# First layer: scores of two heads at a time on half the array's rows, four banks for scores, one weighing block, another order of a row

## The chip, the cores and the metric

The kernel runs on one core of a Trainium2 chip. The core has five engines that run beside each other, each in the order of its own instructions: TensorE (PE, matmuls and transposes; PEld stands for its weight loads), VectorE (DVE), ScalarE (ACT), GpSimd (POOL) and SyncE (SP, which issues the DMAs here). They tell each other by semaphores that work is done. Results of PE land in PSUM, a memory of 128 partitions by eight banks of 512 float32 columns; everything else lies in SBUF or in DRAM. The metric is the time of one execution on the device, in microseconds, the median over runs.

## The reference

An image of 128 channels by 256 rows by 256 columns goes through two attention layers with residual adds:

```python
# layer 0: per image row i, over its 256 positions, 4 heads of 64 channels
x = x + _L0_conv_ref(_gn(x), ...)
    q = proj(wq); k = proj(wk); v = proj(wv)          # each 256 x 128 times the row
    g = sigmoid(proj(wg_w) + wg_b)
    scores = einsum('bhcij,bhcik->bhijk', q, k) * scale + bias[:, :, None, :, :]
    a = softmax(scores, axis=-1)
    o = g * einsum('bhijk,bhcik->bhcij', a, v)
    return einsum('oc,bcij->boij', wrep_w, o) + wrep_b
# layer 1: per channel, over 256 rows, 8 heads of 32 channels, the same in kind
x = x + _L1_conv_ref(_gn(x), ...)
```

Before layer 0 stand group statistics and a layer norm over the whole image.

## The kernel before

After a first pass (statistics and the bias of layer 0, up to some 330 us) layer 0 runs over 256 rows of the image, then layer 1 over 128 channels. Each engine has its own program. The helper `each_row` (L45) calls `row(b, k, prv, cur, nxt)` once per row, in blocks of four rows; the work of a row is spread over three calls. In the call for row r the projections are those of row r + 1 (`nxt`), the scores those of row r (`cur`), and the last part (weighing by v, gates, output) that of row r - 1 (`prv`). So PE's order within a call, written by hand in `row0` (PE's at L589), sets what follows what, and `row0` of ACT and DVE sets theirs.

In layer 0 a row is 128 channels by 256 positions. The inputs of the projections are split into two float16 parts, high and low, and each product of split operands is made of three matmuls (`PARTS`, L495: high by high, high by low, low by high). A row needs:

- projections of q, k, g and v: six matmuls of 128 x 256 each (`project`, L596, and L631 for v), into the banks `psJ`.
- high and low part of q and k: ACT copies the high part to float16 (L767, L769), DVE makes the low part (L945). Both lie in `qk_sb`; `qh`, `kh` tell of the high, `qe`, `ke` of the low parts.
- stacking: SP copies q and k by eight DMAs into `stacked` (L320, L325), so that the 64 channels of a head's high part and the 64 of its low part fill the 128 rows of the array.
- scores: for each head and each half t of the positions two matmuls (L539), into one of two banks `psS`, by turns.
- bias and maximum: DVE adds the bias and takes the row's extreme (L912, twice a head).
- exponentials: ACT, twice a head, each followed by a read of its sum (L743), into `p_sb`.
- turning the probabilities: PE transposes a head's 256 x 256 in four pieces (`turn_probs`, L560) into one of two banks `psT`; ACT copies them to `pT_sb` (L749).
- weighing the values: float32 matmuls of 64 columns of the array (`weigh_values`, L576), two heads at a time on its two column halves, into `psO`; in two blocks, heads 0 and 1 and heads 2 and 3. A float32 matmul stands in the trace as two instructions.
- the sums of the exponentials: DVE inverts them (L918) and spreads them (L920, into `rwide`), PE transposes these (`turn_sums`, L585), DVE multiplies them with the gates (L928).
- gates over the weighed values (L936, to `og_sb`), the copy of v (L940, to `v_sb`), the output matmul (L637) and the residual add (L977, which tells `fin`).

POOL normalises the rows to come and sums the results for layer 1's statistics.

PSUM before: banks 0 and 1 scores, 2 and 3 turned probabilities, 4 to 6 `psJ`, 7 `psO`. In `psJ` bank 4 takes q and g, bank 5 takes k and v, bank 6 the turned sums and the output.

## Time and profile before

| | us |
|---|---|
| median of 3 runs (lowest, highest) | 4812.21 (4809.03, 4817.46) |
| the profiled execution | 4804.68 |
| its span, first to last instruction | 4802.9 |
| PE busy in the span | 4579.5 (95%) |
| DVE busy | 3959.4 (82%) |
| ACT busy | 3806.7 (79%) |
| POOL busy | 2185.5 (46%) |

The span is that of one profiled execution; the durations below come from it. An engine's busy time says how full it is, not whether others wait for it: that is told by the chain that ended last, which follows the work back from the last instruction, at each step to what released it. "Idle before" is time in which an engine stood still ahead of an instruction, with what ended it.

### The profile page before, as it was taken

To read this page: it belongs to the slowest core of one execution; us is meant where nothing else is said; L and a number is where in the kernel's file an instruction comes from. 1 tells how busy PE (TensorE), PEld (TensorE's weight loads), DVE (VectorE), ACT (ScalarE), POOL (GpSimd) and SP (SyncE) were. 2 spreads that over 40 slices of the span, in tenths; PEclk is the share of its full clock that TensorE was granted. 3 is DMA by queue.
4 is the path that set the end of the run, shared out by engine and by line. 5 is a ranking of instruction groups with operands and counts; after the bars stand their busy time and mean duration, and the time that the engine had idled before them with its cause. 6 is when DMAs were issued, how large, how long until landed. Compare 5 with 4: busy or idle time off the path is not lost.

```text
span 4802.9 us, 136268 instructions
## 1 busy us (share of the span) xinstructions
PE 4579.5 (95%) x40196; PEld 3592.0 (75%) x40196; DVE 3959.4 (82%) x12015; ACT 3806.7 (79%) x11656; POOL 2185.5 (46%) x1950
## 2 busy tenths in 40 slices
PE   4549999999999999999999989999999999999999
PEld 0007777777777777777777767888888888888887
DVE  6767888888888888888888878888888888888888
ACT  3437888888888888888888868888888888888887
POOL 3005555555555555555555543333333333333333
PEclk7869999999999999999999999999999999999999
DMA  8974555555555555555545533444444444444443
GB/s 331 336 273 128 134 137 138 135 133 132 135 138 136 136 132 133 135 139 135 136 131 133 137 98 101 105 106 106 106 106 106 106 106 106 106 106 107 107 105 92
DMA packets 492432, 648.94 MB, mean 135 GB/s; under 512 B 82672, under 2 KB 319600, under 8 KB 492400
## 3 DMA queue, kind: packets, MB, share of 16 engines
q1 hardware_dynamic: 492400, 648.55, 48.9%
q8 instruction: 16, 0.26, 0.0%
...
## 4 chain that ended last, share of the span: by engine, by line
PE 92%; DMA 3%; SPq 2%; DVE 1%; issue 1%; ACT 1%; POOL 0%; POOLq 0%; DVEq 0%; ACTq 0%
PE ps L560 18%; PE ps L576 16%; PE ps L599 11%; PE ps L655 10%; PE ps L539 10%; PE ps L550 5%; PE ps L637 5%; PE ps L585 4%; PE ps L631 3%; PE ps L703 3%; PE ps L691 3%; DMA abuf<-in_ln_b_dram 1%; DMA p_sb<-in_ln_b_dram 1%; PE ps L507 1%; PE ps L665 1%
## 5 line engine op out<-in xcount | busy, mean ns | idle before, releaser
L743 ACT ACTIVATE p_sb<-ps,nmax 128x256 f32<-128x256 f32 x4096 | 1922.9, 481 | 496.7 <-DVE nmax L912 483.7
L912 DVE CUSTOM_DVE_ANT_0 ps<-ps,nbias 128x256 f32<-128x256 f32 x4096 | 1654.7, 448 | 343.9 <-PE ps L550 224.6
L560 PE MATMUL ps<-ident_sb,p_sb 128*128 128x128 f32 x8192 | 1230.5, 273 | 0.4 <-ACT p_sb L743 0.4
L749 ACT ACTIVATE pT_sb<-ps 128x512 f32<-128x512 f32 x1664 | 1003.2, 603 | 123.0 <-PE ps L560 118.8
L560 PEld LDWEIGHTS ps<-ident_sb,p_sb 128*128 128x128 f32 x8192 | 960.1, 141 | 21.7 <-ACT p_sb L743 1.0
L743 ACT ACTIVATION_READ_ACCUMULATOR p_sb<-ps,nmax 128x1 f32 x4096 | 856.9, 209 | 0.0
L576 PE MATMUL ps<-pT_sb,v_sb 128*64 128x256 f32 (+1 forms) x8192 | 829.1, 388 | 0.0
L945 DVE SCALAR_TENSOR_TENSOR qk_sb<-ps,qk_sb 128x512 f16<-128x512 f32 x768 | 528.7, 688 | 200.4 <-ACT qk_sb L767 195.5
L539 PE MATMUL ps<-stacked 128*128 128x256 f16 x4096 | 618.0, 274 | 4.5 <-DMA stacked<-qk_sb 2.8
L422 POOL TENSOR_TENSOR sqr<-x 128x512 f32<-128x512 f32 x128 | 133.3, 1041 | 1004.9 <-DVE x L977 1004.9
L912 DVE DVE_READ_ACCUMULATOR2_ANT nmax<- 128x1 f32 x4096 | 577.3, 141 | 0.0
L576 PEld LDWEIGHTS ps<-pT_sb,v_sb 128*64 128x64 f32 (+1 forms) x8192 | 355.1, 122 | 246.7 <-issue 85.7
L539 PEld LDWEIGHTS ps<-stacked 128*128 128x128 f16 x4096 | 380.0, 98 | 142.0 <-ACT p_sb L743 100.5
L454 POOL TENSOR_TENSOR ya<-ya,mean_r 128x512 f32<-128x512 f32 x128 | 164.5, 1285 | 624.5 <-DMA ya<-x_dram 618.7
L460 POOL TENSOR_TENSOR sq<-ya,bo_sb 128x512 f32<-128x512 f32 x128 | 163.6, 1278 | 550.0 <-DVE sq L1019 550.0
L550 PE MATMUL ps<-stacked 128*128 128x256 f16 x2048 | 394.0, 274 | 3.9 <-ACT p_sb L743 2.9
L756 ACT ACTIVATE th_sb<-ps,gb 128x256 f32<-128x256 f32 x768 | 325.2, 483 | 17.5 <-PE ps L655 1.0
L936 DVE TENSOR_TENSOR og_sb<-ps,gr_sb 128x512 f32<-128x512 f32 x384 | 265.7, 692 | 69.2 <-PE ps L576 42.8
L507 PE MATMUL ps<-ya,wb_sb 128*32 128x512 f32 x256 | 170.0, 802 | 156.8 <-DVE ya L815 156.8
L920 DVE COPY rwide<-rinv 128x512 f32<-128x512 f32 x384 | 301.6, 786 | 13.2
L403 POOL TENSOR_TENSOR xln<-x_in,mean_r 128x512 f32<-128x512 f32 x128 | 162.9, 1272 | 294.4 <-DVE tall L903 284.2
L940 DVE COPY v_sb<-ps 128x512 f32<-128x512 f32 x384 | 265.0, 690 | 17.3 <-PE ps L631 2.2
...
## 6 DMA issues: line engine op xcount, KB each, us to landing
...
x_in<-in_x_dram SPq DMA_DIRECT2D x128, 256.0 KB, 3.1
w_in<-in_ln_w_dram SPq DMA_DIRECT2D x128, 256.0 KB, 3.4
b_in<-in_ln_b_dram SPq DMA_DIRECT2D x128, 256.0 KB, 3.6
x_dram<-x SPq DMA_DIRECT2D x128, 256.0 KB, 2.2
ya<-x_dram SPq DMA_DIRECT2D x128, 256.0 KB, 2.7
out_dram<-sq SPq DMA_DIRECT2D x128, 256.0 KB, 2.2
```

The costliest lines, as they stand in the source:

```text
L539: last = mm(psS[h % 2][:, t, :], stacked0[:, par, hh, 0, m, t * P:(t + 1) * P], stacked0[:, par, hh, 1 + a, m, :], start=(a == 0), stop=(a ...
L550: last = mm(psS[h % 2][:, t, :], stacked1[:, par, hh, 0, m, t * P:(t + 1) * P], stacked1[:, par, hh, 1, m, :], start=True, stop=True)
L560: last = nc.tensor.transpose(psT[h % 2][:, u, t * P:(t + 1) * P], p_sb[:, h % 4, t, u * P:(u + 1) * P], ident_sb[:])
L576: last = mm(psO[lo:lo + d, m, :], v_sb[:, par, u, h * d:(h + 1) * d], pT_sb[:, h, u, :], start=(u == 0), stop=(u == JT - 1), skip_group_ch ...
L599: last = mm(psJ[bank][:, m, :], w[:, a, m * P:(m + 1) * P], xr[c], start=(n == 0), stop=(n == 2))
L655: last = mm(psJ[bank][:, m, :], w[:, a, c, m * P:(m + 1) * P], xnT[:, e, c, :], start=(c + n == 0), stop=(c == MT - 1 and n == 2))
L743: nc.scalar.activation(p_sb[:, h % 4, t, :], psS[h % 2][:, t, :], ACT.Exp, bias=nmax[:, par, 2 * h + t:2 * h + t + 1], scale=-1.0, accum_o ...
L749: nc.scalar.activation(pT_sb[:, h], psT[h % 2], ACT.Copy).then_inc(S["pt"], 1)
L756: last = nc.scalar.activation(th_sb[:, par, m, :], psJ[bank][:, m, :], ACT.Tanh, bias=half_bias[:, m:m + 1], scale=0.5)
L912: last = v.tensor_tensor_reduce(psS[h % 2][:, t, :], psS[h % 2][:, t, :], nbias[:, h, t, :], 1.0, BIG, ALU.add, ALU.min, nmax[:, par, 2 * ...
L920: v.tensor_copy(rwide[:].rearrange("p t (h e) -> p t h e", h=nh), rinv[:, 0:nh * JT].rearrange("p (h t) -> p t h", t=JT).unsqueeze(3) .to_ ...
L945: v.scalar_tensor_tensor(out=dst.rearrange("p m j -> p (m j)"), in0=src.rearrange("p m j -> p (m j)"), scalar=scale, in1=high.rearrange("p ...
```

## The change

It touches layer 0 alone (in layer 1 the helpers only take their bank as an argument).

- Scores: no `stacked` in layer 0. A head's 64 channels lie on 64 partitions of `qk_sb`, so a matmul of a head uses 64 rows of the array. `scores0(r, m, par)` does heads 2m and 2m + 1 in one block, alternately on the lower and the upper rows, three matmuls (`PARTS`) for each head and half t: 24 in place of 16 in a row. The eight stacking DMAs go.
- PSUM: banks 0 to 3 scores, one for each head (`psS0`), 4 turned probabilities (`psT0`), 5 and 6 `psJ0`, 7 `psO`. Bank 5 takes q and g; bank 6 takes k, the turned sums, v and the output.
- Weighing: `weigh_values0`, all four heads in one block.
- New orders of a row on PE, ACT and DVE, with waits for the shared banks.

```diff
--- before.py
+++ after.py
+        psS0 = [ps[:, b, :].rearrange("p (t k) -> p t k", t=JT) for b in range(4)]
+        psT0 = ps[:, 4, :].rearrange("p (t j) -> p t j", t=JT)
+        psJ0 = [ps[:, b, :].rearrange("p (t j) -> p t j", t=2) for b in (5, 6)]
...
-                if nxt:
-                    par = (k + 1) % 2
-                    sp.wait_ge(S0["qe"], r + 2)
-                    for hh in range(HH0):
-                        for a in range(2):
-                            sp.dma_start(stacked0[a * D0:(a + 1) * D0, par, hh, 0],
-                                         qk_sb[hh * D0:(hh + 1) * D0, par, a]).then_inc(l0_stacked[par], 16)
-                    sp.wait_ge(S0["ke"], r + 2)
-                    for hh in range(HH0):
-                        for a in range(2):
-                            sp.dma_start(stacked0[a * D0:(a + 1) * D0, par, hh, 1:3],
-                                         qk_sb[hh * D0:(hh + 1) * D0, par, 2:4]).then_inc(l0_stacked[par], 16)
...
-            def scores0(r, h, par, nth):
-                g = r * NH0 + h
-                if h == 0:
-                    pe.wait_ge(l0_stacked[par], nth * (16 * 4 * HH0))
-                wait(pe, S0["exp"], g * 2 - 2)
-                m, hh = h // HH0, h % HH0
+            def scores0(r, m, par):
+
+                wait(pe, S0["exp"], (r * NH0 - NH0 + m * HH0 + HH0) * 2)
                 for t in range(JT):
-                    for a in range(2):
-                        last = mm(psS[h % 2][:, t, :], stacked0[:, par, hh, 0, m, t * P:(t + 1) * P],
-                                  stacked0[:, par, hh, 1 + a, m, :], start=(a == 0), stop=(a == 1))
-                last.then_inc(S0["s"], 1)
+                    for n, (a, c) in enumerate(PARTS):
+                        for hh in range(HH0):
+                            rows = slice(hh * D0, (hh + 1) * D0)
+                            last = mm(psS0[m * HH0 + hh][:, t, :], qk_sb[rows, par, a, m, t * P:(t + 1) * P],
+                                      qk_sb[rows, par, 2 + c, m, :], start=(n == 0), stop=(n == 2))
+                last.then_inc(S0["s"], HH0)
...
+            def turn_probs0(r, h):
+                pe.wait_ge(S0["exp"], (r * NH0 + h) * 2 + 2)
+
+                wait(pe, S0["pt"], r * NH0 + h)
+                for t in range(JT):
+                    for u in range(JT):
+                        last = nc.tensor.transpose(psT0[:, u, t * P:(t + 1) * P],
+                                                   p_sb[:, h, t, u * P:(u + 1) * P], ident_sb[:])
+                last.then_inc(S0["t"], 1)
+
+            def weigh_values0(r, par):
+
+                pe.wait_ge(S0["pt"], (r + 1) * NH0)
+                pe.wait_ge(S0["ve"], r + 1)
+                wait(pe, S0["gate"], r)
+                for m in range(MT):
+                    for u in range(JT):
+                        for hh in range(HH0):
+                            h, lo = m * HH0 + hh, hh * D0
+                            last = mm(psO[lo:lo + D0, m, :], v_sb[:, par, u, h * D0:(h + 1) * D0], pT_sb[:, h, u, :],
+                                      start=(u == 0), stop=(u == JT - 1), skip_group_check=True)
+                last.then_inc(S0["av"], 1)
...
+                if cur:
+                    pe.wait_ge(S0["qe"], r + 1)
+                    pe.wait_ge(S0["ke"], r + 1)
+                    scores0(r, 0, k % 2)
+                if prv:
+                    turn_probs0(r - 1, 2)
+                if nxt:
+                    if k1 % 2 == 0:
+                        pe.wait_ge(S0["ln"], (b + (k == 3)) * 2 + k1 // 2 + 1)
+                    wait(pe, S0["ge"], r + 1)
+                    project(0, split0["q"]).then_inc(S0["q"], 1)
+                if prv:
+                    turn_probs0(r - 1, 3)
+                if nxt:
+                    wait(pe, S0["ve"], r + 1)
+                    wait(pe, S0["fin"], r - 1)
+                    project(1, split0["k"]).then_inc(S0["k"], 1)
+                if cur:
+                    scores0(r, 1, k % 2)
+                if prv:
+                    weigh_values0(r - 1, (k - 1) % 2)
+                    if nxt:
                         pe.wait_ge(S0["ke"], r + 2)
-                        for t in range(JT):
-                            for n, (a, c) in enumerate(PARTS):
-                                last = mm(psJ[1][:, t, :], xr[a][:, t * P:(t + 1) * P], split0["v"][:, c, :],
-                                          start=(n == 0), stop=(n == 2))
-                        last.then_inc(S0["v"], 1)
-                    if prv and h == 3:
-                        pe.wait_ge(S0["gate"], r)
-                        for m in range(MT):
-                            last = mm(psJ[2][:, 0, :], wrep_sb[:, m, :], og_sb[:, m, :],
-                                      start=(m == 0), stop=(m == MT - 1))
-                        last.then_inc(S0["out"], 1)
+                    elif cur:
+                        pe.wait_ge(S0["ve"], r + 1)
+                    wait(pe, S0["fin"], r - 1)
+                    turn_sums(S0, r - 1, psJ0[1])
+                if cur:
+                    turn_probs0(r, 0)
+                if nxt:
+                    pe.wait_ge(S0["qe"], r + 2)
+                    project(0, split0["g"]).then_inc(S0["g"], 1)
+                    pe.wait_ge(S0["ke"], r + 2)
+                    if prv:
+                        pe.wait_ge(S0["gr"], r)
+                    for t in range(JT):
+                        for n, (a, c) in enumerate(PARTS):
+                            last = mm(psJ0[1][:, t, :], xr[a][:, t * P:(t + 1) * P], split0["v"][:, c, :],
+                                      start=(n == 0), stop=(n == 2))
+                    last.then_inc(S0["v"], 1)
+                if cur:
+                    turn_probs0(r, 1)
+                if prv:
+                    pe.wait_ge(S0["gate"], r)
+                    if nxt:
+                        pe.wait_ge(S0["ve"], r + 2)
+                    for m in range(MT):
+                        last = mm(psJ0[1][:, 0, :], wrep_sb[:, m, :], og_sb[:, m, :],
+                                  start=(m == 0), stop=(m == MT - 1))
+                    last.then_inc(S0["out"], 1)
...
+            def exponentials0(r, h, par):
+                act.wait_ge(S0["max"], r * NH0 + h + 1)
+                wait(act, S0["t"], r * NH0 + h - 3)
+                for t in range(JT):
+                    nc.scalar.activation(p_sb[:, h, t, :], psS0[h][:, t, :], ACT.Exp,
+                                         bias=nmax[:, par, 2 * h + t:2 * h + t + 1], scale=-1.0,
+                                         accum_out=rsum[:, par, 2 * h + t:2 * h + t + 1]).then_inc(S0["exp"], 1)
+
+            def copy_turned0(r, h):
+                act.wait_ge(S0["t"], r * NH0 + h + 1)
+                wait(act, S0["av"], r)
+                nc.scalar.activation(pT_sb[:, h], psT0, ACT.Copy).then_inc(S0["pt"], 1)
...
+                if prv:
+                    copy_turned0(r - 1, 2)
+                if cur:
+                    exponentials0(r, 0, k % 2)
+                if prv:
+                    copy_turned0(r - 1, 3)
+                if nxt:
+                    act.wait_ge(S0["q"], r + 2)
+                    wait(act, S0["s"], r * NH0)
+                    nc.scalar.activation(qk_sb[:, par, 0], psJ0[0], ACT.Copy, scale=-SCALE0).then_inc(S0["qh"], 1)
+                if cur:
+                    exponentials0(r, 1, k % 2)
+                if nxt:
+                    act.wait_ge(S0["k"], r + 2)
+                    nc.scalar.activation(qk_sb[:, par, 2], psJ0[1], ACT.Copy).then_inc(S0["kh"], 1)
+                if cur:
+                    exponentials0(r, 2, k % 2)
+                    exponentials0(r, 3, k % 2)
+                    copy_turned0(r, 0)
+                if nxt:
+                    gates(S0, r + 1, psJ0[0], par, gb0)
+                if cur:
+                    copy_turned0(r, 1)
...
+                dve.wait_ge(S["av"], (r + 1) * blocks)
+                wait(dve, S["out"], r)
...
+                if cur:
+                    for h in range(2):
+                        bias_and_max(S0, r, h, NH0, k % 2, nbias0, psS0[h])
+                if prv:
+                    invert_sums(S0, r - 1, NH0, par)
+                if nxt:
+                    low_part(qk_sb[:, par, 1], qk_sb[:, par, 0], psJ0[0], -SCALE0, S0["qh"], S0["qe"], r + 2)
+                if cur:
+                    bias_and_max(S0, r, 2, NH0, k % 2, nbias0, psS0[2])
+                if nxt:
+                    low_part(qk_sb[:, par, 3], qk_sb[:, par, 2], psJ0[1], 1.0, S0["kh"], S0["ke"], r + 2)
+                if cur:
+                    bias_and_max(S0, r, 3, NH0, k % 2, nbias0, psS0[3])
+                if prv:
+                    gates_over_sums(S0, r - 1, psJ0[1], par)
+                    gate_outputs(S0, r - 1, 1)
+                if nxt:
+                    copy_values(S0, r + 1, psJ0[1], par)
+                if prv:
+
+                    kp = (k - 1) % 4
+                    pair, half = kp // 2, kp % 2
+                    dve.wait_ge(S0["out"], r)
+                    if half == 0:
+                        i = b - (k == 0)
+                        dve.wait_ge(S0["res"], i * 2 + pair + 1)
+                        wait(dve, S0["sstep"], (i * 2 + pair - 1) * 3)
+                        wait(dve, c_stored[pair], i * 16)
+                    v.tensor_tensor(x1[:, pair, half * W:(half + 1) * W], psJ0[1][:, 0, :],
+                                    xres[:, pair, half * W:(half + 1) * W], ALU.add).then_inc(S0["fin"], 1)
...
```

The names in the new order: `turn_probs0` is the transposing of a head, `copy_turned0` ACT's copy of it, `exponentials0` ACT's exponentials of a head.

What stands on the engines, row by row of their programs. First PE, in the last row before the loop. Before, from the second weighing block to the output (L576 weighing, L599 projection of g, L539 scores of head 3, L560 turning head 1, L631 projection of v, L637 output):

```order
L576 MATMUL ps<-pT_sb,v_sb 64x256 [waits l0_pt]
L576 MATMUL ps<-pT_sb,v_sb 64x256 x3
L599 MATMUL ps<-xparts,g_parts 128x256 [waits l0_qe]
L599 MATMUL ps<-xparts,g_parts 128x256 x5
L539 MATMUL ps<-stacked 128x256 [waits l0_exp]
L539 MATMUL ps<-stacked 128x256 x3
L560 MATMUL ps<-ident_sb,p_sb 128x128 [waits l0_pt,l0_exp]
L560 MATMUL ps<-ident_sb,p_sb 128x128 x3
L631 MATMUL ps<-v_parts,xparts 128x256 [waits l0_ke]
L631 MATMUL ps<-v_parts,xparts 128x256 x5
L637 MATMUL ps<-og_sb,wrep_sb 128x256 [waits l0_gate]
L637 MATMUL ps<-og_sb,wrep_sb 128x256
```

After, at the same place, from the turning of the sums to the output (L595 sums, L547 turning heads 0 and 1, L609 projection of g, L650 of v, L660 output):

```order
L595 MATMUL ps<-ident_sb,rwide 128x128 [waits l0_wide,l0_fin,l0_ke]
L595 MATMUL ps<-ident_sb,rwide 128x128 x3
L547 MATMUL ps<-ident_sb,p_sb 128x128 [waits l0_pt,l0_exp]
L547 MATMUL ps<-ident_sb,p_sb 128x128 x3
L609 MATMUL ps<-xparts,g_parts 128x256 [waits l0_qe]
L609 MATMUL ps<-xparts,g_parts 128x256 x5
L650 MATMUL ps<-v_parts,xparts 128x256 [waits l0_gr,l0_ke]
L650 MATMUL ps<-v_parts,xparts 128x256 x5
L547 MATMUL ps<-ident_sb,p_sb 128x128 [waits l0_pt,l0_exp]
L547 MATMUL ps<-ident_sb,p_sb 128x128 x3
L660 MATMUL ps<-og_sb,wrep_sb 128x256 [waits l0_ve,l0_gate]
L660 MATMUL ps<-og_sb,wrep_sb 128x256
```

The turned sums wait for `ke` beside `wide` and `fin`, and the output waits for `ve` beside `gate`; four transposes stand between v and the output. No scores are left in this part of a row: both score blocks stand ahead of the weighing.

Second ACT, from the first instruction of a row that works on q. Before (L767 high part of q, L769 of k, L749 copy of turned probabilities, L743 exponentials):

```order
L767 ACTIVATE qk_sb<-ps 128x512 [waits l0_q,l0_stacked1]
L769 ACTIVATE qk_sb<-ps 128x512 [waits l0_k]
L749 ACTIVATE pT_sb<-ps 128x512 [waits l0_t]
L743 ACTIVATE p_sb,rsum<-ps,nmax 128x256 [waits l0_max]
L743 ACTIVATE p_sb,rsum<-ps,nmax 128x256
L749 ACTIVATE pT_sb<-ps 128x512 [waits l0_t]
```

After, from the exponentials of head 0 on (L774 exponentials, L781 copy of turned probabilities, L808 high part of q, L813 of k):

```order
L774 ACTIVATE p_sb,rsum<-ps,nmax 128x256 [waits l0_t,l0_max]
L774 ACTIVATE p_sb,rsum<-ps,nmax 128x256
L781 ACTIVATE pT_sb<-ps 128x512 [waits l0_av,l0_t]
L808 ACTIVATE qk_sb<-ps 128x512 [waits l0_s,l0_q]
L774 ACTIVATE p_sb,rsum<-ps,nmax 128x256 [waits l0_t,l0_max]
L774 ACTIVATE p_sb,rsum<-ps,nmax 128x256
L813 ACTIVATE qk_sb<-ps 128x512 [waits l0_k]
```

The high parts of q and k stood together at the head of a row; now they stand behind the exponentials of heads 0 and 1.

Third DVE, at the start of a row. Before (L945 low part of q, L912 bias and maximum of head 0, L918 and L920 the inverse sums, L945 low part of k):

```order
L945 SCALAR_TENSOR_TENSOR qk_sb<-ps,qk_sb 128x512 [waits l0_qh]
L912 ISA ps,nmax<-ps,nbias 128x256 [waits l0_s]
L912 ISA nmax 128x1
L912 ISA ps,nmax<-ps,nbias 128x256
L912 ISA nmax 128x1
L918 RECIPROCAL rinv<-rsum 128x8 [waits l0_exp]
L920 COPY rwide<-rinv 128x512 [waits l0_den]
L945 SCALAR_TENSOR_TENSOR qk_sb<-ps,qk_sb 128x512 [waits l0_kh]
```

After, from the bias of head 1 on (L958 bias and maximum, of head 1 and then of head 2; L964 and L966 the inverse sums; L992 low part of q, then of k):

```order
L958 ISA ps,nmax<-ps,nbias 128x256 [waits l0_s]
L958 ISA nmax 128x1
L958 ISA ps,nmax<-ps,nbias 128x256
L958 ISA nmax 128x1
L964 RECIPROCAL rinv<-rsum 128x8 [waits l0_exp]
L966 COPY rwide<-rinv 128x512 [waits l0_den]
L992 SCALAR_TENSOR_TENSOR qk_sb<-ps,qk_sb 128x512 [waits l0_qh]
L958 ISA ps,nmax<-ps,nbias 128x256 [waits l0_s]
L958 ISA nmax 128x1
L958 ISA ps,nmax<-ps,nbias 128x256
L958 ISA nmax 128x1
L992 SCALAR_TENSOR_TENSOR qk_sb<-ps,qk_sb 128x512 [waits l0_kh]
```

The low part of q moved from ahead of head 0's bias to behind head 1's bias and the inverse sums, and the bias of head 2 stands between the two low parts.

## Rows read from the trace of the kernel before

**Rows 1.** The page, part 4: shares of the chain that ended last, by engine.
```profile
PE 92%; DMA 3%; SPq 2%; DVE 1%; issue 1%; ACT 1%; POOL 0%; POOLq 0%; DVEq 0%; ACTq 0%
```
**Rows 2.** Windows, 408 to 2837 us: length, busy (instructions), clock, DMA share.
```profile
408.00:2837.00 2429.00, 2429.00 (x19982) 1903.77 (x19981) 1983.04 (x5997) 2002.00 (x5994) 1395.73 (x1248) 1.00 0.51 134
```
**Rows 3.** Chain in order of time: start us, us, what, instructions.
```profile
1509.07 0.44 PE ps L539 x4
1509.51 0.44 PE ps L560 x4
...
1510.82 1.01 PE ps L576 x8
1511.83 0.54 PE ps L539 x4
1512.38 0.56 PE ps L585 x4
...
1516.68 0.87 PE ps L637 x4
...
1518.86 0.44 PE ps L539 x4
```
**Rows 4.** Groups by line, 1000 to 2000 us: busy us, mean ns, idle before.
```profile
L539 PE MATMUL ps<-stacked 128*128 128x256 f16 x1645 | 248.0, 273 | 0.0
...
L539 PEld LDWEIGHTS ps<-stacked 128*128 128x128 f16 x1644 | 152.4, 98 | 54.8 <-ACT p_sb L743 39.6
...
L920 DVE COPY rwide<-rinv 128x512 f32<-128x512 f32 x103 | 100.2, 972 | 3.5
```
**Rows 5.** Timeline of PE: start us, duration us, instruction, idle before.
```profile
1505.20 0.60 PE L539 MATMUL ps<-stacked 128*128 128x256 f16 x4
...
1506.08 0.82 PE L631 MATMUL ps<-v_parts,xparts 128*128 128x256 f16 x6
...
1512.31 0.63 PE L585 MATMUL ps<-ident_sb,rwide 128*128 128x128 f32 x4
```
**Rows 6.** Timeline of DVE, the same stretch.
```profile
1501.01 0.43 DVE L920 COPY rwide<-rinv 128x512 f32<-128x512 f32 x1
...
1506.00 0.43 DVE L912 CUSTOM_DVE_ANT_0 ps<-ps,nbias 128x256 f32<-128x256 f32 x1 [0.65 <-PE ps L539]
...
1506.93 0.69 DVE L940 COPY v_sb<-ps 128x512 f32<-128x512 f32 x1
...
1509.08 0.69 DVE L945 SCALAR_TENSOR_TENSOR qk_sb<-ps,qk_sb 128x512 f16<-128x512 f32 x1 [0.86 <-ACT qk_sb L767]
1509.70 0.43 DVE L912 CUSTOM_DVE_ANT_0 ps<-ps,nbias 128x256 f32<-128x256 f32 x1
...
1510.43 0.20 DVE L918 RECIPROCAL rinv<-rsum 128x8 f32<-128x8 f32 x1
1510.67 1.50 DVE L920 COPY rwide<-rinv 128x512 f32<-128x512 f32 x1
```
**Rows 7.** Waits of the whole execution: who waited for whom, us, times, longest.
```profile
PEld ps L539 <- DMA stacked<-qk_sb: 3.4, 2, 3.1
```
**Rows 8.** Timeline of layer 0's start, where PE waits for ACT.
```profile
365.55 0.84 ACT L756 ACTIVATE th_sb<-ps,gb 128x256 f32<-128x256 f32 x2
...
366.44 0.55 PEld L599 LDWEIGHTS ps<-xparts,q_parts 128*128 128x128 f16 x6 [0.56 <-ACT th_sb L756]
```
**Rows 9.** Timeline of ACT, the same stretch.
```profile
1503.77 0.59 ACT L749 ACTIVATE pT_sb<-ps 128x512 f32<-128x512 f32 x1
1504.24 0.48 ACT L743 ACTIVATE p_sb<-ps,nmax 128x256 f32<-128x256 f32 x1
...
1504.69 0.49 ACT L743 ACTIVATE p_sb<-ps,nmax 128x256 f32<-128x256 f32 x1
...
1506.91 0.47 ACT L743 ACTIVATE p_sb<-ps,nmax 128x256 f32<-128x256 f32 x1
...
1508.45 0.60 ACT L767 ACTIVATE qk_sb<-ps 128x512 f16<-128x512 f32 x1 [0.52 <-PE ps L599]
```

96 lines of the change are left out of this document (14 added, 82 removed).

## The prediction

> **What bounds the kernel now.** I read the page first, for the shares of the chain that ended last: the matmul engine (PE) holds 92% of it [rows 1]. Then the busy times of the stretch from 408 to 2837 us, which lies wholly in layer 0 [rows 2]: PE is busy for all of it at a granted clock of 1.00. One row of the image takes 80 PE instructions (16 for scores, 16 turning probabilities, 16 weighing values, 4 turning sums, 24 projecting, 4 for the output), so 19982 of them are 249.8 rows and a row takes 2429.00 / 249.8 = 9.72 us. The chain in order of time [rows 3] shows how a row is filled. Four scores or four transposes cost 0.44 us; a score matmul lasts 273 ns, and four in a row 0.60 us [rows 4, 5], so one follows the other every (0.60 - 0.273) / 3 = 0.109 us. A weighing block stands with 1.01 us and makes the four matmuls after it 0.54 instead of 0.44. The output matmul takes 0.87, or 0.217 per instruction. Sixty short slots at 0.109, two weighing blocks at 1.11 and 0.87 are 9.63 us. The row that is shown runs from 1509.07 to 1518.86, 9.79; its turning of the sums takes 0.56 instead of 0.44, because the wide copy of the inverse sums (L920) is late. That copy takes 1.50 us in one row and 0.43 in the next [rows 6], 0.97 in the mean [rows 4]. So PE loses about 0.12 us in every second row and runs without a gap otherwise. A PE that is full can gain only by less work, and loses by each wait that is put in front of it.
>
> **What the change saves on PE.** The scores of a head pair become 12 matmuls of 64 rows each, two beside each other on the two halves of the array: 12 slots for a row in place of 16, if halves overlap. No row of before has two row halves. The nearest is the weighing block, whose instructions use 64 columns each: its eight would take 8 x 0.217 = 1.74 us one after the other and take 1.01, so halves of columns do overlap. I take 12 slots: 1.31 us instead of 1.74. The other bound is no overlap, 24 slots, 2.62.
>
> Changes of the array's shape cost too. A weighing block needs 4 x 0.217 = 0.87 us of streaming and takes 1.11 with the slower start behind it, so its two borders cost 0.24, 0.12 each. Before there are four borders in a row; after, with two score blocks and one weighing block that follows the second of them directly, five. PE's work becomes 44 x 0.109 + 1.31 + 0.87 + 8 x 0.217 + 5 x 0.12 = 9.31 us, 0.32 less. If PE stayed full and lost the 0.06 of mean wait as well, that would be 0.38 to 0.41 us a row.
>
> The Trainium skill (TensorE: Matmul & The Clock Gate, The mechanism) says that a weight load overlaps matmuls in flight only when the row group differs. In this kernel loads of 98 ns and full-height matmuls run at one pair every 0.109 us [rows 3, 4], which leaves no room for loads that wait, so here the trace disagrees. By that rule a slot of a pair, whose row groups repeat, would be 0.109 + 0.098 = 0.207 us, the scores of a row 2.48, and the time close to that of the rival without overlap.
>
> The stacking DMAs (8 a row on SP's queue) go. In all of the kernel PE waited for them in two places, 3.4 us together in the weight loads [rows 7]; that is a saving of some 3 us at the start of layer 0 and nothing in the rows. The DMA engines are not a bound at a share of 0.51 [rows 2].
>
> **What the change puts in front of PE.** Four banks now hold scores, so one bank (not two) is left for turned probabilities and two (not three) for everything else. In the second of these the k projection, the turned sums, the v projection and the output follow each other, and each waits for the reader of the one ahead. Two of the waits lie where PE has little else:
>
> - The output waits for the copy of v (ve). From the first v matmul it is 0.82 + 0.03 us until VectorE (DVE) starts that copy, 0.69 for the copy [rows 5, 6] and 0.05 to wake PE [rows 8], 1.59 in all. PE has six v slots and four transposes there, 1.09. That is a wait of 0.50 us, in every row.
> - Turning head 3 waits until ScalarE (ACT) has copied head 2 out of the one bank: 0.60 + 0.03 + 0.60 + 0.05 = 1.28 us after the start of head 2, and PE has ten slots, 1.09. Wait 0.19.
>
> A third comes from the order on ACT and DVE. The turning of the sums waits for the low part of k (ke). With all starts counted from the first score matmul of a row:
>
> - Scores of heads 0 and 1: 0.82, and 0.20 until DVE starts on the bias (from 1505.80 to 1506.00) [rows 5, 6]: 1.02.
> - Bias and maximum of head 0, until ACT's exponential starts (1506.00 to 1506.91): 0.91, at 1.93 [rows 6, 9].
> - ACT then goes through exponentials of head 0 (two of 0.45), the copy of head 3 (0.47), the high part of q (same shape, 0.47), exponentials of head 1 (0.90) and the high part of k (0.60 and 0.03 to DVE, as q's in 1508.45 to 1509.08): 1.93 + 0.90 + 0.47 + 0.47 + 0.90 + 0.63 = 5.30 [rows 6, 9].
> - Low part of k 0.69, and 0.14 until PE starts (the late copy ends at 1510.67 + 1.50 = 1512.17, PE starts at 1512.31): 6.13 [rows 5, 6].
>
> PE itself would be there at 5.9 (scores 0.65 and a border, head 2, q, the wait of 0.19, head 3, k, a border, scores and a border, weighing 1.74 and its borders), so it waits some 0.2. And this is a closed loop: from 6.13 PE goes through 14 slots (sums, head 0, gates) 1.53, v until DVE starts 0.85, its copy 0.69, the wake-up 0.05, the output 0.87 and a border 0.12, and reaches the next row's scores at 10.24 us. Nothing in it can start earlier by PE's being faster, so the 0.32 that PE saves is not seen.
>
> In rows with the slow wide copy DVE is the later one: 1.02, two bias steps at 0.73 (1509.70 to 1510.43), the reciprocal 0.24, the copy 1.42 until the next may start, the low part of q 0.62, bias of head 2 0.73 [rows 6], low part of k 0.69 and 0.14 make 6.33, so 10.44. The copy is slow in half of the rows now, and I leave that share as it is, for want of a row that tells otherwise: the mean is 10.34 us a row. If no copy were slow it is 10.24, if all were, 10.44.
>
> Edits with no price of their own: the one weighing block has the same instructions as the two; gating by VectorE has one more wait (out of the row before), long over by then; the bias of head 1 finds its scores ready. ACT and DVE are busy 82% of the time [rows 2], 8.0 us a row, and have room.
>
> **The sum.** 10.34 - 9.72 = 0.62 us for each of 256 rows, 159 us, less 3 at the start. Layer 1 is not touched. The profiled execution took 4804.7 us (its span of 4802.9 and 1.8 around it), which makes 4961; the median of the runs shown is 7.5 higher than the profiled one, and I say 4964.
>
> **The rivals.**
> - *PE stays full* (faster). If the loop were in truth shorter than PE's own 9.31 us, the change would give 9.72 - 9.31 = 0.41 us a row, 105 us, and about 4705. For it speaks that PE is the bound of before in every view; against it that the waits for v's copy and for head 2 rest on durations seen hundreds of times. Its place is the output's wait for ve; the loop would have to be wrong by 1.0 us of 10.3. At 0.62 it would break even.
> - *Row halves do not overlap* (much slower). The scores take 24 slots: 9.31 + 1.31 = 10.62, with the two local waits 0.69, 11.31 us; PE reaches the turning of the sums later than ke then, so that wait is gone. 1.59 x 256 makes 407, and about 5216. The trace shows only column halves overlapping. The change would then not do what it says. The result by the skill's rule above, 9.31 + (2.48 - 1.31) + 0.69 = 11.17 us and about 5180, shares this rival's chance.
> - *A slower slot for a pair*, 0.15 instead of 0.109, lengthens both score blocks by 0.25 us; the loop has one of them ahead of the bias, and with the second the wait at the sums is used up: 10.6, about 5030.
>
> **How the numbers follow.** The loop, with its two bounds on the copy (10.24 and 10.44 us, so 4942 and 4993) and the small borders and wake-ups (0.1 us a row to either side, 26 us), has 0.72, with 4915 to 5020 as its own range; the slower slot 0.08; no overlap 0.10; PE full 0.07; something near the old pace, because the loop is half a microsecond shorter than I count, 0.03, of which 0.01 goes to faster and 0.02 to the same. The range of 4905 to 5035 holds the first two cases, 0.80. A change under 0.2% (10 us) can't be told from none by a measurement of this kernel. Faster 0.08, the same 0.02, slower 0.90.
>
> **What would show it.** Right: in the profile after, PE has idle time in layer 0 ahead of the output (about 0.5, until the copy of v), ahead of the turned sums (0.2 to 0.4, until the low part of k) and ahead of head 3's turning (0.2, until ACT's copy); a row takes 10.2 to 10.5 us, in turns; the chain that ended last passes through ACT and DVE, no longer through PE alone; score matmuls start in pairs a few nanoseconds apart. Wrong: pairs of scores that start 0.109 us apart (no overlap), or a PE with no gaps and rows of 9.3 us (then the waits were hidden), or the output starting right behind the transposes.

## The result and the profile after

The changed kernel takes 5009.18 us (median of 4 runs, 5006.78 to 5012.37) where the kernel before took 4812.26 in the same session: a ratio of 1.0409, 95% interval 1.0391 to 1.0427. The change costs 4%. The prediction said slower and 4964 us; the direction and the mechanism hold, the size was 45 us short.

The page of the changed kernel, part 4, answers [rows 1]:

```profile
PE 78%; DVE 12%; issue 4%; DMA 3%; SPq 2%; ACT 1%; POOL 0%; DVEq 0%; POOLq 0%; ACTq 0%
```

The matmul engine's share of the chain fell from 92% to 78%, and the vector engine (DVE) now stands in the chain with 12%. The scalar engine (ACT) stays at 1%, though the prediction had the chain pass through it too. In order of time the chain goes back from the low part of k (L992) to the bias of head 2 (L958) and from there to the second score block (L526):

```profile
1511.19 0.78 PE ps L526 x12
...
1512.03 0.40 issue
1512.42 0.42 DVE ps L958
...
1513.28 0.63 DVE qk_sb L992
```

The 0.40 us it puts down to nothing that the profile shows. In them DVE is at the low part of q (from 1511.81, in the DVE lines below), for which it had waited 0.86 us until ACT wrote the high part. The timelines thus lead back to ACT where the chain leads to PE; a run below decides between the two.

The windows view of layer 0 answers [rows 2] (columns as there):

```profile
408.00:3050.00 2642.00, 2527.77 (x22124) 1784.74 (x22118) 1882.33 (x6035) 1967.04 (x6036) 1400.22 (x1252) 1.00 0.15 49
```

A row of the image is 88 PE instructions now (24 for scores), so 22124 of them are 251.4 rows of 10.51 us, 0.79 more than before. PE was busy for all of the stretch before and is idle for 114 us of it now, at the same granted clock of 1.00 (the 2.4 GHz level). The DMA share fell from 0.51 to 0.15. The 0.79 us times 256 rows is 202 us of the 206.3 by which the spans differ (5009.2 and 4802.9). The first output of layer 0 comes at 392.5 us instead of 388.4; kernels that share the same code ahead of it ranged from 385.4 to 394.5 here, so those 4 us are no property of the change.

One row in the timeline of PE (start us, duration us, instruction, idle before):

```profile
1507.72 0.83 PE L526 MATMUL ps<-qk_sb 64*128 64x256 f16 x12
1508.48 0.66 PE L547 MATMUL ps<-ident_sb,p_sb 128*128 128x128 f32 x4
1508.97 0.82 PE L609 MATMUL ps<-xparts,q_parts 128*128 128x256 f16 x6
1509.91 0.63 PE L547 MATMUL ps<-ident_sb,p_sb 128*128 128x128 f32 x4
1510.38 0.82 PE L609 MATMUL ps<-xparts,k_parts 128*128 128x256 f16 x6
1511.13 0.83 PE L526 MATMUL ps<-qk_sb 64*128 64x256 f16 x12
1511.89 1.95 PE L560 MATMUL ps<-pT_sb,v_sb 128*64 128x256 f32 x16
1513.96 0.66 PE L595 MATMUL ps<-ident_sb,rwide 128*128 128x128 f32 x4
...
1515.54 0.82 PE L650 MATMUL ps<-v_parts,xparts 128*128 128x256 f16 x6
1516.37 0.63 PE L547 MATMUL ps<-ident_sb,p_sb 128*128 128x128 f32 x4
1517.24 1.10 PE L660 MATMUL ps<-og_sb,wrep_sb 128*128 128x256 f32 x4 [0.24 <-DVE v_sb L987]
1518.27 0.83 PE L526 MATMUL ps<-qk_sb 64*128 64x256 f16 x12
```

Twelve score matmuls take 0.83 us, and one alone lasts 0.27, so (0.83 - 0.27) / 0.109 is five steps: six pairs, side by side. The single records agree: this block's matmuls start at 1507.718 and 1507.721, 1507.837 and 1507.840, and so on, 3 ns apart within a pair and some 0.11 us from pair to pair. The row halves overlap, as predicted. The losses are in the starts. Head 1's four transposes start at 1516.37 and leave room for the next matmul at 1516.37 + 4 x 0.109 = 1516.81; the output starts at 1517.24, 0.43 late. The bracket names the wait, the copy of v, but says 0.24: it counts from the end of the last matmul, which stays in flight after the next one could have started. In the same way the turned sums start 0.19 late (weighing with its borders takes 1.88 in rows without a wait, as shown below), head 3's turning 0.28, and head 1's 0.17.

The waits view from 1000 to 2000 us, where 95 rows lie (who waited for whom, us in total, times, longest):

```profile
PEld ps L595 <- DVE qk_sb L992: 51.2, 95, 0.6
...
PEld ps L660 <- issue: 42.6, 95, 0.5
...
PE ps L660 <- DVE v_sb L987: 22.8, 95, 0.2
```

The waits stand in every row, 95 times in 95. ACT in the same row, three lines of its timeline from which the length of the loop is read below:

```profile
1509.78 0.47 ACT L774 ACTIVATE p_sb<-ps,nmax 128x256 f32<-128x256 f32 x1
...
1511.17 0.60 ACT L808 ACTIVATE qk_sb<-ps 128x512 f16<-128x512 f32 x1
...
1512.55 0.63 ACT L813 ACTIVATE qk_sb<-ps 128x512 f16<-128x512 f32 x1
```

And DVE in it:

```profile
1508.80 0.43 DVE L958 CUSTOM_DVE_ANT_0 ps<-ps,nbias 128x256 f32<-128x256 f32 x1 [0.30 <-PE ps L526]
...
1510.52 0.43 DVE L966 COPY rwide<-rinv 128x512 f32<-128x512 f32 x1
1511.81 0.69 DVE L992 SCALAR_TENSOR_TENSOR qk_sb<-ps,qk_sb 128x512 f16<-128x512 f32 x1 [0.86 <-ACT qk_sb L808]
...
1513.21 0.69 DVE L992 SCALAR_TENSOR_TENSOR qk_sb<-ps,qk_sb 128x512 f16<-128x512 f32 x1
...
1516.40 0.69 DVE L987 COPY v_sb<-ps 128x512 f32<-128x512 f32 x1 [0.26 <-PE ps L650]
```

### The profile page after: what moved, and what is told of

Same layout as the page of the kernel before. It is cut to its first block, busy times and chain, and to the rows that moved or that the text cites. A ratio compares the mean times of both kernels' runs of the same rounds, so it can differ in the third digit from the quotient of the medians.

```text
span 5009.2 us, 140066 instructions
## 1 busy us (share of the span) xinstructions
PE 4668.3 (93%) x42244; PEld 3457.8 (69%) x42244; DVE 3844.4 (77%) x12015; ACT 3756.3 (75%) x11656; POOL 2185.2 (44%) x1950
## 4 chain that ended last, share of the span: by engine, by line
PE 78%; DVE 12%; issue 4%; DMA 3%; SPq 2%; ACT 1%; POOL 0%; DVEq 0%; POOLq 0%; ACTq 0%
PE ps L609 10%; PE ps L678 10%; PE ps L570 9%; PE ps L547 8%; PE ps L526 8%; PE ps L660 6%; PE ps L586 5%; PE ps L537 5%; PE ps L595 4%; DVE ps L958 4%; DVE v_sb L987 4%; PE ps L650 3%; PE ps L726 3%; PE ps L714 3%; DVE qk_sb L992 3%
## 5 line engine op out<-in xcount | busy, mean ns | idle before, releaser
L958 DVE CUSTOM_DVE_ANT_0 ps<-ps,nbias 128x256 f32<-128x256 f32 x4096 | 1643.8, 448 | 323.1 <-PE ps L537 223.0
L774 ACT ACTIVATE p_sb<-ps,nmax 128x256 f32<-128x256 f32 x2048 | 957.6, 476 | 133.9 <-DVE nmax L958 132.3
L781 ACT ACTIVATE pT_sb<-ps 128x512 f32<-128x512 f32 x1024 | 610.2, 596 | 555.9 <-PE ps L547 536.1
L992 DVE SCALAR_TENSOR_TENSOR qk_sb<-ps,qk_sb 128x512 f16<-128x512 f32 x768 | 531.1, 692 | 226.2 <-ACT qk_sb L808 221.3
L547 PE MATMUL ps<-ident_sb,p_sb 128*128 128x128 f32 x4096 | 643.9, 280 | 37.6 <-ACT pT_sb L781 4.3
L570 PE MATMUL ps<-ident_sb,p_sb 128*128 128x128 f32 x4096 | 615.0, 273 | 0.0
L547 PEld LDWEIGHTS ps<-ident_sb,p_sb 128*128 128x128 f32 x4096 | 442.2, 140 | 220.8 <-issue 217.3
L958 DVE DVE_READ_ACCUMULATOR2_ANT nmax<- 128x1 f32 x4096 | 575.5, 141 | 0.0
L560 PE MATMUL ps<-pT_sb,v_sb 128*64 128x256 f32 x4096 | 498.5, 385 | 0.7 <-ACT pT_sb L781 0.7
L570 PEld LDWEIGHTS ps<-ident_sb,p_sb 128*128 128x128 f32 x4096 | 479.9, 141 | 12.2 <-ACT p_sb L766 0.4
L766 ACT ACTIVATION_READ_ACCUMULATOR p_sb<-ps,nmax 128x1 f32 x2048 | 427.5, 209 | 0.0
L526 PE MATMUL ps<-qk_sb 64*128 64x256 f16 x6144 | 424.8, 271 | 0.0
L774 ACT ACTIVATION_READ_ACCUMULATOR p_sb<-ps,nmax 128x1 f32 x2048 | 418.9, 205 | 0.0
L537 PE MATMUL ps<-stacked 128*128 128x256 f16 x2048 | 394.1, 274 | 3.9 <-ACT p_sb L766 2.9
L1027 DVE TENSOR_TENSOR x<-ps,xres 128x256 f32<-128x256 f32 x256 | 108.5, 424 | 362.8 <-PE ps L660 362.8
L560 PEld LDWEIGHTS ps<-pT_sb,v_sb 128*64 128x64 f32 x4096 | 271.3, 136 | 165.7 <-issue 53.6
L526 PEld LDWEIGHTS ps<-qk_sb 64*128 64x128 f16 x6144 | 257.6, 94 | 163.1 <-issue 138.5
```

What stands on the lines that cost most here:

```text
L526: last = mm(psS0[m * HH0 + hh][:, t, :], qk_sb[rows, par, a, m, t * P:(t + 1) * P], qk_sb[rows, par, 2 + c, m, :], start=(n == 0), stop=(n ...
L537: last = mm(psS[h % 2][:, t, :], stacked1[:, par, hh, 0, m, t * P:(t + 1) * P], stacked1[:, par, hh, 1, m, :], start=True, stop=True)
L547: last = nc.tensor.transpose(psT0[:, u, t * P:(t + 1) * P], p_sb[:, h, t, u * P:(u + 1) * P], ident_sb[:])
L560: last = mm(psO[lo:lo + D0, m, :], v_sb[:, par, u, h * D0:(h + 1) * D0], pT_sb[:, h, u, :], start=(u == 0), stop=(u == JT - 1), skip_group ...
L570: last = nc.tensor.transpose(psT[h % 2][:, u, t * P:(t + 1) * P], p_sb[:, h % 4, t, u * P:(u + 1) * P], ident_sb[:])
L766: nc.scalar.activation(p_sb[:, h % 4, t, :], psS[h % 2][:, t, :], ACT.Exp, bias=nmax[:, par, 2 * h + t:2 * h + t + 1], scale=-1.0, accum_o ...
```

## The experiments

Two theories were set against each other. The loop theory: a row is a closed chain of hand-overs (scores, bias, exponentials, copies of q and k, low part of k, turned sums, v, copy of v, output, scores of the next row) that is longer than PE's own work. The work theory: the half-row pairs and the changes of the array's shape are themselves what costs, and the waits only lie in gaps that PE could not have used. Times are medians of 4 runs; the ratio is to the kernel before, run in the same session; the row is the mean time from one output to the next between 1000 and 2000 us of one execution. Of each edit the main lines are shown. The one weighing block and the new orders were not run apart from the rest.

| kernel | us | ratio (95% interval) | row, us |
|---|---|---|---|
| changed | 5009.2 | 1.0409 (1.0391 to 1.0427) | 10.51 |
| output in a bank of its own | 4892.0 | 1.0166 (1.0149 to 1.0183) | 10.04 |
| turned sums in a bank of their own | 4976.7 | 1.0339 (1.0322 to 1.0357) | 10.36 |
| both | 4890.8 | 1.0162 (1.0145 to 1.0179) | 10.03 |
| turned tiles over three banks alone | 5007.6 | 1.0413 (1.0396 to 1.0431) | 10.51 |
| all three | 4727.4 | 0.9820 (0.9804 to 0.9836) | 9.40 |
| all three, head 3's turning and copy earlier | 4718.3 | 0.9809 (0.9793 to 0.9825) | 9.37 |
| changed, half of the weighing | 5009.3 | 1.0421 (1.0403 to 1.0438) | 10.51 |
| all three, half of the weighing | 4722.1 | 0.9818 (0.9801 to 0.9834) | 9.40 |
| all three, head by head | 4834.7 | 1.0052 (1.0036 to 1.0069) | 9.84 |
| changed, stacked scores | 5308.0 | 1.1039 (1.1021 to 1.1057) | 11.65 |
| before, scores on half the rows | 5249.3 | 1.0911 (1.0893 to 1.0929) | 11.43 |

**The output gets another bank.**

```diff
-                    if nxt:
-                        pe.wait_ge(S0["ve"], r + 2)
                     for m in range(MT):
-                        last = mm(psJ0[1][:, 0, :], wrep_sb[:, m, :], og_sb[:, m, :],
+                        last = mm(psO[:, 0, :], wrep_sb[:, m, :], og_sb[:, m, :],
...
```

With it the weighing waits for `fin` (the residual add of the row before) in place of `gate`, and k's projection and the sums no longer wait for `fin`. These waits are long over in the changed kernel: the add starts at 1508.07 and takes 0.42, the projection starts at 1510.38, the weighing at 1511.89.

> Output's two matmuls go into the first half of the weighing's own bank (free once the gate has read it) instead of the bank that holds v. Loop theory (a row of 10.51 us is a closed chain of hand-overs between TensorE, ScalarE and VectorE, TensorE's own work being 9.3): output no longer waits for the copy of v, which costs 0.24 us of TensorE's time a row in the changed kernel, so 0.2 to 0.3 us a row, times 255 rows: 4930 to 4960 us. Work theory (the half-row pairs and the five borders themselves are what is longer, and the waits shown only lie in their gaps): no change, 5005 to 5012 us.

Measured 4892: 117 us less, 0.47 us a row. The loop theory holds in direction, but the gain was under-estimated, because 0.24 was read off the wait row. By the starts the output was 0.43 late, and its own four instructions took 0.07 longer behind a wait (1.10 and 1.03). The output now follows the transposes at 0.46, and the next late one is head 1's turning (v starts at 1512.29, turning could start at 1512.29 + 0.65 = 1512.94, and starts at 1513.12):

```profile
1512.29 0.82 PE L648 MATMUL ps<-v_parts,xparts 128*128 128x256 f16 x6
1513.12 0.63 PE L547 MATMUL ps<-ident_sb,p_sb 128*128 128x128 f32 x4
1513.58 1.03 PE L656 MATMUL ps<-og_sb,wrep_sb 128*128 128x256 f32 x4
1514.54 0.83 PE L526 MATMUL ps<-qk_sb 64*128 64x256 f16 x12
```

**The turned sums get another bank.**

```diff
-                        pe.wait_ge(S0["ke"], r + 2)
-                    turn_sums(S0, r - 1, psJ0[1])
+                        pe.wait_ge(S0["exp"], r * NH0 * 2 + 2)
+                    turn_sums(S0, r - 1, psS0[0])
...
```

With it v no longer waits for `gr` (DVE's read of the turned sums); the next row's scores do.

> The turned sums go into the first score bank, free after head 0's exponentials, instead of the bank that holds k. Loop theory: the turned sums no longer wait for k's low part, which leaves the loop's link from k to the sums; a gap of 0.58 us ahead of the sums' weight loads shrinks to what the wide copy leaves, 0.15 to 0.25 us a row, 4945 to 4972 us. Work theory: no change, 5005 to 5012 us.

Measured 4977, 0.15 us a row less: the link from k to the sums belongs to the loop. The gain is the least that was expected, and the time lies 5 us above the range given for it.

**Both**, the two diffs together.

> Both edits together. Loop theory: the gains do not add, since then head 1's turning, which waits for ScalarE's copy of head 0 out of the one bank for turned tiles, is the late one: 0.25 to 0.35 us a row, 4920 to 4945 us. If the waits were independent delays their gains would add: 0.45 us a row, about 4895 us. Work theory: 5005 to 5012 us.

Measured 4891, the same as the first alone. The gains do not add (117 and 32 us would make 4860), but the loop theory's 4920 to 4945 us is missed, as the first edit already gave more than the 0.2 to 0.3 us expected of it. That the time lies at the 4895 us named for independent delays is chance, as the first edit alone reaches it. The row in PE's timeline shows who took over:

```profile
1503.61 0.82 PE L645 MATMUL ps<-v_parts,xparts 128*128 128x256 f16 x6
1504.61 0.63 PE L547 MATMUL ps<-ident_sb,p_sb 128*128 128x128 f32 x4 [0.19 <-ACT pT_sb L774]
1505.08 1.03 PE L653 MATMUL ps<-og_sb,wrep_sb 128*128 128x256 f32 x4
```

Head 1's turning waits for the scalar engine's copy of head 0 out of the only bank for turned tiles; it starts 1504.61 - (1503.61 + 0.65) = 0.35 late instead of 0.18.

**Turned tiles over three banks, alone.** Heads 0 and 3 stay in their bank, head 1 goes to head 2's score bank, head 2 to head 3's.

```diff
-        psT0 = ps[:, 4, :].rearrange("p (t j) -> p t j", t=JT)
+        psT0 = [ps[:, b, :].rearrange("p (t j) -> p t j", t=JT) for b in (4, 2, 3, 4)]
...
-                wait(pe, S0["pt"], r * NH0 + h)
+                if h in (0, 3):
+                    wait(pe, S0["pt"], r * NH0 + (0 if h == 0 else 1))
...
```

A head that goes to a score bank waits for the exponentials that read that bank, and the second score block for ACT's copies out of its banks.

> The changed kernel with the spread of turned tiles over three banks alone; output and turned sums stay in the bank of k and v. It takes away the waits of head 1's and head 3's turning for a copy, gaps of 0.26 and 0.37 us ahead of TensorE's weight loads in each row. Loop theory: these two lie beside the loop, which goes through k's low part, the sums, v and v's copy to the output; the output's wait only grows by as much: 5000 to 5012 us. Independent delays: 0.3 to 0.5 us a row less, 4880 to 4930 us.

Measured 5007.6, no change, though the waits for the copies are gone. In the waits view (1000 to 2000 us) they have gone over to the two that lie on the loop:

```profile
PE ps L663 <- DVE v_sb L990: 41.7, 95, 0.4
PE ps L598 <- DVE qk_sb L995: 38.1, 95, 0.4
```

The wait ahead of the output was 22.8 us and is 41.7; the one ahead of the sums showed on PE's loads alone and now stands with 38.1 on its matmuls too. A wait beside the loop costs nothing, and taking it away alone gives nothing.

This run also decides what the chain view left open. Head 3's wait between the two score blocks is gone, and the second block starts 3.09 us after the first (1500.81 and 1503.90 in PE's timeline) instead of 3.41 (1507.72 and 1511.13); the row stays at 10.51. So the loop does not go through PE there, and what is left leads to ACT's high part of q, at 1511.17 in the changed kernel. From it two ways reach the low part of k at 1513.21: ACT's own, whose high part of k ends at 1512.55 + 0.63 = 1513.18, and DVE's, by the low part of q and the bias of head 2. They end too close together to say which one sets it.

**All three**, the diffs above together.

> Both edits, and the turned tiles spread over three banks: heads 0 and 3 in the bank for turned tiles, head 1 in the score bank of head 2, head 2 in that of head 3 (each free after its exponentials). Then no turning waits for a copy just made. Loop theory: the loop is opened and TensorE's own work bounds the row, 9.4 to 9.6 us: 0.9 to 1.1 us a row less than 10.51, 4730 to 4780 us, under the kernel before the change (4812). Work theory: 5005 to 5012 us.

Measured 4727 us, 3 us below the range expected, 282 less than the changed kernel and 1.8% under the kernel before. The three edits alone gave 117, 32 and 2. The windows view of layer 0:

```profile
408.00:2700.00 2292.00, 2292.00 (x21464) 1757.61 (x21464) 1783.25 (x5852) 1878.69 (x5854) 1363.93 (x1220) 1.00 0.16 56
```

And part of a row in PE's timeline:

```profile
1505.75 1.95 PE L563 MATMUL ps<-pT_sb,v_sb 128*64 128x256 f32 x16
1507.63 0.66 PE L598 MATMUL ps<-ident_sb,rwide 128*128 128x128 f32 x4
...
1509.87 0.60 PE L550 MATMUL ps<-ident_sb,p_sb 128*128 128x128 f32 x4
1510.30 1.06 PE L656 MATMUL ps<-og_sb,wrep_sb 128*128 128x256 f32 x4
1511.30 0.83 PE L528 MATMUL ps<-qk_sb 64*128 64x256 f16 x12
```

PE is busy for all of the stretch again, and the output starts 0.43 behind the transposes. All 88 instructions of a row, pairs and borders included, fit into 9.40 us, so the work theory's 10.5 us of work falls. Four banks for scores are still in use; it was the sharing of the others that made the loop.

**Half of the weighing left out**, in the changed kernel and in the one with all three edits.

```diff
-                    for u in range(JT):
+                    for u in range(1):
...
```

> The changed kernel with half of the weighing left out: 8 of its 16 matmuls a row (only the first half of the keys is weighed), in a place that the loop goes past beside ScalarE's chain. Of TensorE's own work that takes 4 steps of 0.2155 us, 0.86 us a row. Loop theory: the turned sums behind it wait for k's low part anyway, so nothing changes: 5000 to 5012 us. Work theory: 0.86 times 255 less, about 4790 us. If half of the row's excess is work: about 4900 us.

> On the version with own banks: the same half of the weighing left out (8 of 16 matmuls a row). If TensorE's work alone bounds that version: 0.86 us a row less, about 4510 us. If the closed loop lies just under the work, as its milestones say (the gate ends just before the output wants it): only 0 to 0.2 us a row less, 4675 to 4727 us, with an idle TensorE ahead of the output in its place.

Measured 5009.3 and 4722.1: neither moves, though 0.86 us of work a row is gone. In the changed kernel PE waits that much longer at the turned sums, in the other at the output for the gate. The waits view (1000 to 2000 us) of the changed kernel with half of the weighing:

```profile
PE ps L595 <- DVE qk_sb L992: 89.8, 95, 1.0
```

The same view of the version with all three edits and half of the weighing:

```profile
PE ps L656 <- DVE og_sb L979: 66.5, 106, 0.6
```

The first settles the changed kernel: with 0.86 us less of PE's work its row is the same. The second says that in the version with all three edits the loop alone is 9.40 us long, the whole of its row; the next run gives the work.

**Head 3 earlier in the version with all three edits.** On PE ahead of the q product, its copy on the scalar engine ahead of head 0's exponentials.

```diff
                     turn_probs0(r - 1, 2)
+                    turn_probs0(r - 1, 3)
                 if nxt:
...
                     project(0, split0["q"]).then_inc(S0["q"], 1)
-                if prv:
-                    turn_probs0(r - 1, 3)
...
```

> The version with own banks (4727 us), with head 3's turning put ahead of the q product and its copy ahead of head 0's exponentials. That shortens the loop's second half (q's and k's copies come after one copy less) but no work of TensorE's. If TensorE's work of 9.39 us a row is what bounds that version, with the loop just under it: no change, 4715 to 4730 us. If the loop still decides, as half of the weighing left out seemed to say: 0.05 to 0.15 us a row less, 4690 to 4715 us.

Measured 4718, a row of 9.37: in the range for no change. PE's instructions follow each other without a late start here, so 9.37 is the work of a row; the output takes 1.03 where it took 1.06 before, so in the version before this one the loop was longer than the work by 0.03. It is the lowest median of this study, 1.9% under the kernel before, but the intervals do not tell it from the version before it.

**Head by head instead of pair by pair**, in the version with all three edits.

```diff
-                for t in range(JT):
-                    for n, (a, c) in enumerate(PARTS):
-                        for hh in range(HH0):
+                for hh in range(HH0):
...
+                    for t in range(JT):
+                        for n, (a, c) in enumerate(PARTS):
...
```

Each head now has its own increment of the scores' semaphore, in place of one for the pair.

> On the version with own banks (4727 us, a row of 9.39 us in which TensorE is always busy): head by head instead of pair by pair, so that no two half-row matmuls stand side by side; same instructions. If the two halves of a pair run at once, the 12 slots of 0.109 us become 24: 1.31 us a row more, 335 us, about 5060 us. If they ran one after the other anyway: no change, 4727 us.

Measured 4835, 0.44 us a row more: neither of the two answers. PE's timeline has the block at

```profile
1504.88 1.06 PE L528 MATMUL ps<-qk_sb 64*128 64x256 f16 x12
```

so (1.06 - 0.27) / 0.109 is 7.2 steps, where pairs need 5 and a start strictly in order would need 10 (five for each head; head 1's first could start beside head 0's last). The single records show how: head 0's six start at 1504.881, 1505.001, .111, .220, .329 and .438 (the last one carries the increment of head 0's semaphore), head 1's six at 1505.119, .239, .348, .457, .566 and .676. Head 1 begins on its idle half while three of head 0's matmuls, ahead of it in the program, have not started. Without pairs the version with all three edits is 0.5% slower than the kernel before.

**One part undone: stacked scores in the new order.**

```diff
+                    sp.wait_ge(S0["qe"], r + 2)
...
+                            sp.dma_start(stacked0[a * D0:(a + 1) * D0, par, hh, 0],
...
-                            last = mm(psS0[m * HH0 + hh][:, t, :], qk_sb[rows, par, a, m, t * P:(t + 1) * P],
+                            last = mm(psS0[m * HH0 + hh][:, t, :], stacked0[:, par, hh, 0, m, t * P:(t + 1) * P],
```

> The changed kernel with one part undone: the scores use all 128 rows again, from tiles stacked by the DMA as before the change (8 slots of 0.109 us a block of two heads, head 0 finished after 0.44 us instead of 0.65, signalled for each head), with the new order, banks and weighing block kept. Work of TensorE: 4 slots more and two borders less, about 0.25 us a row more. Loop theory: the loop starts 0.2 us earlier in a row, since VectorE gets head 0's scores earlier; 0 to 0.25 us a row less, 4945 to 5010 us. Work theory: 0.25 us a row more, about 5073 us. If the stacked tiles came late for the next row (3.4 us of landing after k's low part, which ends about 4 us before the row does): more than 5073.

Measured 5308: the last branch, the stacked tiles come late. The timeline of SyncE's queue:

```profile
1500.39 2.38 SPq L323 DMA_DIRECT2D stacked<-qk_sb  x4
1502.82 2.52 SPq L328 DMA_DIRECT2D stacked<-qk_sb  x4
```

PE's timeline, where the scores of the next row start:

```profile
1507.28 1.04 PE L542 MATMUL ps<-stacked 128*128 128x256 f16 x8 [1.05 <-DMA stacked<-qk_sb]
```

And the waits view, 1000 to 2000 us:

```profile
PE ps L542 <- DMA stacked<-qk_sb: 90.1, 86, 1.1
```

The expectation counted the landing of one DMA (3.4 us after k's low part) and not the eight that SyncE issues one after the other, 0.6 us each: from the end of q's low part (1500.36) to the scores 6.9 us pass. In the changed kernel the same distance is 1518.27 - (1511.81 + 0.69) = 5.77 us. So the changed kernel's order has no room for the stacking: the tiles come some 1.05 us late in every row. For the same reason this run does not tell what the half rows alone are worth.

**The other part alone: half rows in the old order.**

```diff
...
-                    for a in range(2):
-                        last = mm(psS[h % 2][:, t, :], stacked0[:, par, hh, 0, m, t * P:(t + 1) * P],
+                    for n, (a, c) in enumerate(PARTS):
+                        last = mm(psS[h % 2][:, t, :], qk_sb[rows, par, a, m, t * P:(t + 1) * P],
```

> The kernel before the change, with only the scores taken from half the rows: each head's six products stand alone between full-row matmuls in the old order, its two score banks, weighing blocks and turning banks kept, and the stacking DMA left out. By the work of TensorE: 6 steps of 0.109 us instead of 4 and up to two borders of 0.1 us for each of 4 heads, 0.9 to 1.7 us a row more, 5040 to 5240 us. If the stacked DMA (0.51 of the DMA engines) or its waits had held the old kernel up: less, down to 4812.

Measured 5249 (a row of 11.43, 1.71 more), 9 us above the range. A head that stands alone between full-row matmuls:

```profile
1504.23 0.82 PE L589 MATMUL ps<-xparts,k_parts 128*128 128x256 f16 x6
1504.98 0.83 PE L529 MATMUL ps<-qk_sb 64*128 64x256 f16 x6
1505.73 0.66 PE L550 MATMUL ps<-ident_sb,p_sb 128*128 128x128 f32 x4
```

Six matmuls now take as long as twelve in pairs, 0.75 from start to start instead of 0.44 [rows 3], and the product ahead of them 0.75 instead of 6 x 0.109 = 0.65: 0.41 us for this head, and about as much for each of the other three. Half rows pay only in pairs here. The two pairs of this change fill four banks with scores, and that is what made the rest share theirs.

## Why the prediction was right, and where it was not

**The closed loop is the bound: right.** Work on PE can be taken away without effect (5009.3 with half of the weighing), and a wait beside the loop too (5007.6 with three banks for turned tiles), while each link of the loop that is cut by itself gives time (117 and 32 us). The rival with a full PE at 4705 us describes what is there once the loop is cut: 4718 to 4727.

**The length of the loop: too short by 0.27 us, 10.24 against 10.51.** From the first score of the row (1507.72): VectorE's bias at 1.08 (predicted 1.02), head 0's exponentials at 2.06 (1.93), the low part of k at 5.49 (5.30), the turned sums at 6.24 (6.13), the copy of v at 8.68 (8.51), the output at 9.52 (9.25), the next row at 10.55 (10.24). The output starts 0.84 after the copy of v starts, not 0.74: 0.69 of copy and 0.15 until PE starts, where the prediction took 0.05 from [rows 8]. The exponentials start 0.98 after the bias instead of 0.91. Hand-overs between engines make 0.14 of the whole (0.05 more ahead of the bias, 0.07 ahead of the exponentials, 0.10 ahead of the output, 0.08 less ahead of the sums). The rest is work that takes a little longer than counted: ACT from the exponentials to the low part of k 3.43 for 3.37, the fourteen slots behind the sums 1.58 for 1.53, the output up to the next scores 1.03 for 0.99. From link to link that is 0.06, 0.07, 0.06, -0.08, 0.06, 0.10 and 0.04 more than predicted, 0.31 in this row, which is 0.04 longer than the mean row. The prediction had put borders and wake-ups at 0.1 us a row to either side; that is the mis-sized term, worth 0.27 x 256 = 69 us.

**The slow wide copy in half of the rows: wrong.** The prediction kept the share of before (972 ns in the mean, [rows 4]) for want of a row. In the changed kernel it is never slow:

```profile
L966 DVE COPY rwide<-rinv 128x512 f32<-128x512 f32 x95 | 43.4, 457 | 3.2
```

so rows do not go by turns, and the 0.10 us that the mean of 10.34 had on top is not there. This error hid part of the one above: 0.27 too little and 0.10 too much leave 0.17 us a row, 44 us where 45 were missed (the small terms, of the start and of the step from one execution to the median, nearly cancel). That the forecast came so close is in part luck.

What makes the copy slow can be read from the traces. One that starts while GpSimd (POOL) stands still takes 0.43 us. One that starts beside a GpSimd instruction ends 0.28 to 0.29 us after that instruction does. That holds before the change and in all twelve changed versions, from 450 to 2700 us, for each of the three GpSimd instructions seen there. So its length is set by how far that instruction has got: before, 0.05 us (the copy starts at 1510.67 [rows 6]); after, 1.07 us.

```profile
1510.62 1.27 POOL L425 TENSOR_TENSOR sum<-sum,sqr 128x512 f32<-128x512 f32 x1
```

The row after the one shown above, in the changed kernel:

```profile
1519.96 1.27 POOL L411 TENSOR_TENSOR sum<-sum,x 128x512 f32<-128x512 f32 x1
...
1521.03 0.48 DVE L966 COPY rwide<-rinv 128x512 f32<-128x512 f32 x1
```

The slow copy thus hung on where GpSimd stood, which the new order of a row moved; with half rows in the old order it is slow in every second row again (1.17 in most).

**The single waits: places right, one missing.** The output's wait was predicted at 0.50 and is 0.43 by the starts; the sums' 0.2 and is 0.19; head 3's 0.19 and is 0.28. Head 1's turning, 0.17, was not seen at all. It costs the changed kernel nothing, but as soon as the two others are gone it is the late one, 0.35 (in the run with both edits), so whoever repairs the kernel needs it.

**PE's work of 9.31 us: near.** It is 9.37 where PE never waits. Pairs run at 0.109 us as assumed, so the rivals without overlap and with a slower slot fall. The borders were put at 5 x 0.12; a product ahead of a score block takes 0.75 instead of 0.65, a score block 0.76 where six steps are 0.65, the weighing 1.88 where eight steps of 0.2155 are 1.72. The Trainium skill (TensorEngine Tiling (Array Packing), Tiling Modes) says that a change of the tiling mode drains the engine; these tenths at each change agree with it.

**The rule on weight loads** of the Trainium skill (TensorE: Matmul & The Clock Gate, The mechanism), by which a pair would take 0.207 us, is not seen: from the first to the last of six pairs whose row groups repeat it is five steps of 0.109.

**The 3 us saved on the stacking DMA: not seen.** The first output comes anywhere from 385.4 to 394.5 us in kernels with the same code ahead of it. And the DMA was costed as an edit with no other effect, where in the new order it would have been the longest link (5308 us with it).
